# Two moves in the order of a software-pipelined decoder loop: q products ahead of the final projection, low halves ahead of a sum

## What was changed

Two lines move, and nothing is added or taken away. In TensorE's stream `final` goes from the head of the iteration to behind `scan_turn(3)` and `q_mm(n + 1)`. In VectorE's stream `x2_lo` goes from behind `sums`, `block_norm` and `ln_c` to ahead of `sums`.

```diff
             for n in range(UNITS):
-                if n >= 4 and n % 2 == 0:
-                    final((n - 4) // 2)
                 if n == 4:
                     scan_turn(3)
                 if 0 < n < UNITS - 1:
                     q_mm(n + 1)
+                if n >= 4 and n % 2 == 0:
+                    final((n - 4) // 2)
                 if n == 1:
                     scan_turn(1)
                 if n >= LAG:
...
                 if n >= 3 and n % 2 == 1:
                     turn_o((n - 3) // 2)
+                if n >= 8 and n % 2 == 0:
+                    x2_lo((n - 8) // 2)
                 if n >= 1:
                     sums(n - 1)
                 if n == 1:
                     block_norm()
                 if n >= 5 and n % 2 == 1:
                     ln_c((n - 5) // 2)
-                if n >= 8 and n % 2 == 0:
-                    x2_lo((n - 8) // 2)
                 if n == 14:
                     route_b(0)
                     route_halves(0)
```

## The program it belongs to

```python
x = _layernorm(x + attn(x, ...))             # 16 heads of 128
x = _layernorm(x + qh * scan(decay, ctx*ctx))  # _L0_xattn_ref(x, ctx, ctx, decay)
x = _layernorm(x + ffn(x, ...))              # 8 experts, top 2, and a shared expert
# attn:
q    = rms(rope(h @ w_qc @ w_qup))
sws  = q @ sw_k.T / sqrt(D)                  # causal inside 64 tokens
p    = softmax(concat([sws, sink]))
attn = p @ sw_v + sparse_out
o    = grouped(attn, group_w) @ final_w      # the final projection
```

## Where the time went without the edit

| what | before |
|---|---|
| time, median of 3 runs | 277.21 us (276.17 to 278.54) |
| the profiled execution's own time | 276.29 us |
| its span in the trace | 274.4 us |
| PE busy | 239.0 us (87%) |
| VectorE busy | 172.0 us (63%) |
| ScalarE busy | 165.4 us (60%) |
| GpSimd busy | 170.1 us (62%) |
| chain that ended last | PE 50%, DVE 17%, ACT 12%, POOL 10% |

### One profiled run, no edit

The page is one execution under the profiler, slowest core; times in us unless marked ns, Lnnn a source line. Parts: engine busy times, 40 slices in busy tenths (PEclk is TensorE's granted clock), DMA queues, the critical chain, the costliest instruction groups (busy, mean ns, idle before and its releaser), DMA issues.

```text
span 274.4 us, 6117 instructions
## 1 busy us (share of the span) xinstructions
PE 239.0 (87%) x1925; PEld 192.6 (70%) x1925; DVE 172.0 (63%) x408; ACT 165.4 (60%) x544; POOL 170.1 (62%) x187
## 2 busy tenths in 40 slices
PE   6999669797898979599978998999899999999910
PEld 2656456675677767478756887889599999999900
DVE  0357977849999797679686866695343333321692
ACT  2489875989788969588856433431345555553123
POOL 8384867787899697978966858570024444444063
PEclk9999999999999999999979999999999999999965
DMA  5990301208598976556058089532423433112813
GB/s 180 394 310 4 76 0 32 48 17 227 164 238 287 276 198 186 152 148 144 0 124 246 25 226 256 174 123 82 123 68 114 123 118 121 59 60 76 302 45 115
DMA packets 59439, 38.83 MB, mean 142 GB/s; under 512 B 35888, under 2 KB 55088, under 8 KB 59408
## 3 DMA queue, kind: packets, MB, share of 16 engines
q1 hardware_dynamic: 38928, 23.30, 29.7%
q10 hardware_dynamic: 18608, 9.89, 12.2%
q0 software_dynamic: 1872, 5.25, 5.4%
HBM read 18.05 MB, written 16.18 MB: 125 GB/s over the span
## 4 chain that ended last, share of the span: by engine, by line
PE 50%; DVE 17%; ACT 12%; POOL 10%; issue 5%; DMA 3%; ACTq 0%; SPq 0%; POOLq 0%; DVEq 0%
PE ps_s L1030 6%; ACT junk L503 5%; PE ps_p L1077 4%; PE ps_o L1077 3%; PE ps_q L1056 3%; PE ps_q L729 3%; ACT xT_sb L512 3%; PE ps_q L731 3%; PE ps_q L730 3%; PE ps_q L1057 3%; PE ps_q L1058 3%; DMA xT_sb<-xT_in 3%; POOL s_sb L1208 2%; POOL q_r L1155 2%; POOL s_ex L1201 2%
## 5 line engine op out<-in xcount | busy, mean ns | idle before, releaser
L1259 POOL DMA_INDIRECT picked<-ye,xg x23 | 22.1, 959 | 44.0 <-ACT ye L668 43.7
L503 ACT ACTIVATE junk<-ps_q 128x128 f32<-128x128 f32 x128 | 33.7, 326 | 0.0
L503 ACT ACTIVATION_READ_ACCUMULATOR junk<-ps_q 128x1 f32 x128 | 31.8, 257 | 0.0
L1155 POOL TENSOR_TENSOR q_r<-q_r,nhalf 128x8 f32<-128x8 f32 x16 | 28.0, 1749 | 1.3
L1193 POOL TENSOR_TENSOR qs<-q_a,q_b 128x512 f32<-128x512 f32 x16 | 22.3, 1394 | 9.8 <-DVE q_b L1376 9.8
L492 ACT COPY qs<-ps_q 128x512 f32<-128x512 f32 x32 | 18.5, 592 | 12.5 <-PE ps_q L731 11.1
L1208 POOL TENSOR_TENSOR s_sb<-s_ex,l_sb 128x512 f32<-128x512 f32 x16 | 18.5, 1157 | 11.5 <-DVE l_sb L1420 11.4
L1646 DVE TENSOR_TENSOR xg_lo<-ps_t,xg_hi 128x256 fp32r<-128x256 f32 x23 | 9.8, 424 | 24.2 <-ACT xg_hi L647 24.2
L1030 PE MATMUL ps_s<-sw_dn,s_sb 128*128 128x256 f32 (+1 forms) x96 | 24.1, 384 | 0.5 <-DVE acc L1639 0.4
L639 ACT ACTIVATE act_g<-ps_q 128x256 f32<-128x256 f32 (+3 forms) x18 | 8.2, 457 | 24.9 <-PE ps_q L731 24.9
L1201 POOL TENSOR_TENSOR s_ex<-s_raw,m_sb 128x520 f32<-128x520 f32 x16 | 20.0, 1249 | 3.2 <-DVE m_sb L1411 3.2
(11 more groups left out here) (246 smaller groups left out, 726.9 us busy)
## 6 DMA issues: line engine op xcount, KB each, us to landing
slots<-pad ACTq DMA_DIRECT2D x8, 1024.0 KB, 4.8
vg<-vg_tok SPq DMA_DIRECT2D x32, 128.0 KB, 3.0
xg<-slots SPq DMA_DIRECT2D x23, 136.0 KB, 2.1
yy<-picked SPq DMA_DIRECT2D x4, 512.0 KB, 5.6
sw_raw<-wffn_in SPq DMA_DIRECT2D x6, 256.0 KB, 4.1
e_raw<-wffn_in SPq DMA_DIRECT2D x16, 88.0 KB
xT_sb<-xT_in SPq DMA_DIRECT2D x2, 512.0 KB, 5.9
w_raws<-w_qup_in SPq DMA_DIRECT2D x2, 512.0 KB, 8.6
```

The costliest lines, as they stand in the source:

```text
L503: nc.scalar.activation(junk[:, c % 2], ps_q[:, h * D:(h + 1) * D], ACT.Square, accum_out=q_ss[:, u % 2, h:h + 1]).then_inc(s_q_ss, 1)
L1155: return nc.gpsimd.tensor_tensor(dst, dst, nhalf[0:rows, 0:dst.shape[-1]], ALU.pow)
L1259: nc.gpsimd.indirect_dma_start(out=picked, out_offset=bass.IndirectOffsetOnAxis(ap=xg[:, i % XB, HID:HID + 1].bitcast(U32), axis=0), in_=y ...
```

## Timing with the edit

The edit cost 1.1% of the run time.

| what | before | after |
|---|---|---|
| time, median | 276.69 us (276.14 to 278.54, 4 runs) | 280.34 us (279.41 to 281.24, 4 runs) |
| ratio to before | | 1.0111, 95% interval 1.0071 to 1.0151 |
| the profiled execution's own time | 276.29 us | 281.24 us |
| its span in the trace | 274.4 us | 279.3 us |

A forecast was written before the change was run, and what follows sets the result against it. No engine was taken as full; a ring of waits through VectorE, GpSimd, ScalarE and TensorE bounds the loop. The sum was 277.2 - 1.2 (low halves of x2) = 276.0 us, range 274.0 to 277.8 us.

The forecast's parts named there:

- The q products and the projection: TensorE's loop: putting the final projections behind the q products gains 0 to 0.3 us, about 0.05 us in the iteration examined.
- The low halves of x2: VectorE, three even units: moved ahead of the sum into idle time, 0.38 + 0.39 + 0.39 = 1.2 us leave the waits.
- The strongest way to a loss: the squares: TensorE: q products wait for ScalarE's squares and hold a ready projection, some 0.4 us at six even units, giving 278.4 us.

## Looking back

### Why the prediction was wrong

The forecast was 276.0 us, a gain of 1.2 us; measured were 280.34 us, a loss of 3.65 us. The main cause of the loss is one of the six moved projections, the first, in iteration 4. There the change puts it not only behind the q products but also behind the turn of the scan result, which waits for ScalarE. Two runs show it: with this projection alone put back, the changed kernel took 277.58 us in place of 280.34 us (ratio to before 0.9995, interval 0.9957 to 1.0034); with it alone moved, the kernel before took 279.69 us in place of 276.85 us (1.0089, interval 1.0055 to 1.0123, that is 1.5 to 3.4 us). A third run tells what it is about the place: with only the scan turn put last in that iteration and every projection left behind the q products, the time was 276.34 us.

The cost has two parts. The loop's pace is set by a ring of waits, from VectorE's scores over GpSimd, ScalarE and VectorE's sum to TensorE's turns and back. In the kernel before, the projection ran in a gap of TensorE; after, it runs in that ring, 0.87 us. And the gap, now empty for 2.6 us, was followed by a granted clock of 0.50, at which the q products came 0.43 us apart in place of 0.23 us: 1.59 us. Both figures compare single traces of three kernels: the stretch from the scan turn to the turn of q took 2.28 us before, 4.74 us with this projection alone moved, and 3.15 us with the gap then filled by useless products, where the clock stayed at 1.00. The times agree, 278.63 us with the gap filled (1.36 us behind the kernel before) and 279.69 us without (2.84 us behind), but their intervals overlap, so the split rests on the traces.

Point by point:

- **The q products and the projection: a gain of 0 to 0.3 us was forecast.** This is the step that failed. It was worked out from one iteration, at 98 us, and from waits between 60 and 160 us, and taken to hold for all six. Iteration 4 lies ahead of that stretch and has one more step, the scan turn, which the diff shows between the old and the new place of the projection; its wait for ScalarE was put at nothing. Measured there: a loss of 2.84 us. For the later five iterations the forecast isn't contradicted: with only the first projection put back, neither a gain nor a loss could be measured.
- **The low halves of x2: 1.2 us were to leave the ring.** This term of the sum was wrong in size too. VectorE's move alone took 277.25 us against 276.85 us (interval of the ratio 0.9988 to 1.0051, and 1.2 us would be 0.9957). The chain of waits did run through the low halves, but beside it GpSimd's own work was, at two of the three, only about half a microsecond short of setting the ring. In one iteration GpSimd's subtraction came 0.57 us earlier and then stood directly behind its root of the squares; at its normalisation of the probabilities 0.19 us of that were left. By the end of the loop the trace of that run had gained 0.62 us, about half of the forecast; the measured times don't show even that, and why stays open.
- **The strongest way to a loss: the squares.** The forecast named it and priced it at 2.4 us: the q products would wait for ScalarE's squares and hold a projection that was ready, at each of six iterations. Waits came at four of the six (0.87, 0.44, 0.98 and 0.87 us in the trace after), but the projection has time there: with the first one put back and these waits left, the time could not be told from that of before. So the loss did not come the way that was named.
- **What stays open.** In the profiled execution after, the ring falls back by another 0.56 us at the normalisation of unit 8, behind the issue of one DMA on ScalarE that took 1.91 us (0.60 us in the trace before), and by 0.70 us at that of unit 11, at a granted clock of 0.50; behind the loop, between 195 and 203 us, by 1.0 us, again with half the clock. None of these was tested by itself. The second needs none of the five later projections: the trace with the first alone moved falls back by 0.90 us at the same unit, at the same clock. With the first projection put back the times leave room for at most 0.9 us of lasting loss there.

### What to carry to other kernels

When an instruction is moved behind another in an engine's stream, it inherits every wait between its old and its new place; look at each iteration in which something extra stands between them, above all the first and the last. A gap that an engine has anyway is worth filling, and an instruction that fills one can cost more than its own time when it is taken out: here 0.87 us by its place and 1.59 us by the clock, for a projection of about 1 us. And before a piece on the chain of waits is counted as a gain, look how far behind the next engine in the ring is: where GpSimd had been idle for only about 0.55 us ahead of its following step, taking a low half of 0.4 us out of its way gave 0.2 us, where it had not been idle at all that gave nothing, and where it had been idle for 1.70 us it gave 0.35 us.

### What the runs showed of the hardware

- Idle times of 2.61 and 2.62 us of TensorE were followed by the lower level of the granted clock (0.50) in both traces with that gap, for over 3 us, and the clock stayed at 1.00 in the trace in which the gap was filled. In one of the two it was still 1.00 in the first microsecond of work behind the gap.
- A gap of that size isn't always followed by a drop. In iteration 12 TensorE waits for GpSimd in all seven traces: behind 2.48, 2.47 and 2.27 us the clock fell to 0.50 in three of them, and behind 2.27 (twice), 2.47 and 3.13 us it stayed at 1.00 in the other four. In iteration 15 the kernel before has 0.62 and 0.53 in the windows from 140 to 142 and from 142 to 144 us, behind a wait of 1.93 us; the other six traces have waits of 1.79 to 1.91 us there and no drop.
- Issuing the same DMA (`slots<-pad_to`) in iteration 8 took ScalarE 0.60 us in three of the traces and 1.21, 1.55, 1.91 and 2.40 us in the other four, and in the longest cases its evacuations behind it came that much later: with 2.40 us the next copy started 2.57 us behind the start of the exponential ahead of it, with 0.60 us 0.78 us behind.
